# Start of a two-layer transformer kernel: raw weights by another queue, keys first, idle matmuls before the first max tile, a new order of steps

## The chip, the cores and the metric

The kernel runs on all 8 cores of one Trainium2 chip. The metric is the device time in microseconds of the slowest core. Each core works on 4 of the 32 batches; no core sends anything to another.

## The reference

The input x is 32 x 512 x 256. Two pre-norm layers follow one another; each adds an attention and a feed-forward result to x.

```python
def layer0_attention(x):                # 16 heads of 16, one common key and value head
    q = (x @ w_q.T).reshape(B, S, 16, 16); k = x @ w_k.T; v = x @ w_v.T
    attn = softmax(einsum('bshd,btd->bhst', q, k) * softmax_scale)
    return einsum('bhst,btd->bshd', attn, v).reshape(B, S, D) @ w_out.T
def layer0_ffn(x):                      # x and kernel scaled, cast to fp8, multiplied, scaled back
    ...
def layer1_attention(x):                # 16 heads with keys and values of their own
    scores = einsum('bhqd,bhkd->bhqk', q, k) / 4 + alibi_bias     # -inf above the diagonal
    return softmax(scores) @ v @ w_out.T
def layer1_ffn(x):
    lilora = up_aux @ (lora_up @ (lora_down @ down_aux))
    return x @ W.T + b + x @ lilora.T
x = x + layer0_attention(layernorm(x)); x = x + layer0_ffn(layernorm(x))
x = x + layer1_attention(layernorm(x)); x = x + layer1_ffn(layernorm(x))
```

## The kernel before

Each core runs layer 0 (`layer_mqa`, L196) and layer 1 (`layer_causal`, L972) over its 4 batches in one program. Every engine has one instruction stream, and its order is written out by hand: the string `ORDER` (L76) lists steps, a word each, `3*max` three times, and a `+` behind the name of a step of layer 1. `joint_order` (L167) turns the words into steps (layer, batch c, kind, number k), counting up batch and number of each kind; each engine walks through the whole list and takes what is its own. In the functions `sync`, `tensor`, `scalar`, `vector` and `gpsimd` of the two layers, `body(c, kind, k)` issues a step's instructions for that engine, with semaphore waits. So an instruction that waits holds all later steps of its engine, and moving a word moves the step on all engines at once. A step (c, k) is written below as kind(c, k).

The steps that matter here:

- load_x(c): SyncE (SP) loads x. stat1(c, 0 to 3): VectorE takes mean and variance of a 128-row part. norm1(c): GpSimd (POOL) makes the reciprocal deviation (L673 to L678), then x is normalised (L688) on VectorE if the step stands in the set `ON_VECTOR`, otherwise on POOL.
- xt(c, 0 and 1): TensorE transposes the normalised x (L503), ScalarE copies it out (L642) and VectorE or POOL makes a lower part, so that a number is a sum of two (cut_x; L851 for the first batch).
- qk(c, 0 and 1), kv(c), v(c): TensorE's projections, six matmuls each for qk and kv (L510, L518). split_qk and split_kv split queries and keys into two parts (L694, L696), load_q and load_k put them into the operands `q_op` and `k_op` by DMA (L405, L384).
- max(c, 0 to 63): a scores tile on TensorE (L442) into one of 3 PSUM banks, of which VectorE takes the row maximum (L800). split(c, k), m(c, k), load_m(c, k): the maxima are split, transposed (L487 and below) and loaded as two more rows of `q_op`, so that exp(c, ..) computes scores less the maximum (L455) and ScalarE takes the exponential (L576) into `probs`. pv multiplies with the values (L475).
- weights(0, 0 and 1), cut+, clear+: split weights are prepared on VectorE and POOL; POOL's `late_weights` counts six steps, for which m(0,0) and the first exp wait (L487, L574).
- raw+: SP issues eight raw weights of layer 1 into the `probs` buffer, which stands empty until the first exp (L1109 to L1117), and the ALiBi rows q_aux and k_aux (L1118, L1119). lora+: TensorE waits for all eight (L1225) and multiplies the LoRA factors (L1226 to L1231) with copies by ScalarE in between (L1385, L1387); VectorE adds the result to W (L1605) and splits it (L1500, L1502). park+: SP stores the split weights to memory (2.5 MB) until layer 1 begins.

Before the change the order of the start is: SP issues x(0), the first weights, other constants, the raw weights, q_aux, k_aux, load_x(1), load_q. POOL clears both halves of `q_op` (L906), then does norm1(0)'s part and clears v_first (L1734). TensorE waits for the first weights, then xt, xt, qk, kv, qk, v, lora, max. VectorE's list has xt, xt, qk, stat1(1, 0 and 1), weights(0,1), split_kv(0), the other stat1(1), the LoRA weights, max. m(0,0) follows max 18, the first exp follows 32 max tiles.

Of the kernel before, what the change touches and what calls it, by code (L numbers as in the profile page):

```python
# [81 lines left out]
load_res max 2*exp v 2*exp|split_qk|max max norm1 max cut_x 3*exp max cut_x pv 2*load_q 2*exp|max max stat1 split_qk
exp pv max m 2*exp|max exp split_kv exp pv exp 2*max exp max split max otr 2*exp max exp max pv m 2*max 3*exp pv max
exp 2*xt 2*exp 2*max exp load_k pv 2*max|exp load_k max exp pv stat1 exp load_m max exp load_m exp max exp pv max
2*exp max exp 2*max exp pv max exp 2*max split exp pv 2*exp otr cut_ont m 2*max|exp stat1 max qk otr 2*max exp max
exp pv exp max stat1 max exp kv exp 2*max ont 2*max exp ont exp max v split exp max 2*load_q exp 2*max exp max exp m
max exp cut_ont exp max stat1 pv max exp max qk out max exp norm1 max exp stat2 out pv exp split_qk exp load_m max
exp max 2*pv stat2 exp 2*stat2 max load_x exp norm2 over max split max exp pv otr 2*max|exp exp load_m max pv exp
exponent max exp 2*max m 2*load_q pv xt exp max exp otr magic fp8 max xt 2*exp|max load_m max 3*exp max pv max 2*exp
pv 2*cut_x max exp 2*max 2*exp ft split load_k 2*max exp pv max load_res max 2*exp m 2*exp|max ffn otr 2*max exp max  # L90
exp load_k exp split_qk load_m 2*exp|max pv exp finish 2*exp|max max pv 2*exp|max qk exp split split_kv max exp
2*load_q max exp max pv 3*exp 3*max exp pv load_m kv 2*max|exp pv m 2*max exp max ffn exp 2*max exp otr exp 3*max
exp finish ont cut_ont ont exp max exp load_m 2*max exp 2*pv exp max split store 3*exp 2*max exp max out m stat2
2*max stat2 exp max out cut_ont norm2 2*load_q over exp max load_k max 2*exp pv load_k max exp v exp max exp stat2
max exp pv exp split_qk max exp stat2 load_m qk max otr split stat1+ 3*max 2*exp pv magic m exp fp8 3*max|exp finish
cut_ont norm1+ exponent exp max 2*pv exp load_x+ 2*exp cut_x+ 3*max otr exp max pv exp max load_m exp max pv exp max
split 2*exp max stat1+ exp 2*max pv max 2*exp finish max exp 2*load_q exp m pv cut_ont exp 2*max ft 2*max 2*exp
stat1+ exp 2*max exp pv 2*exp|max ffn cut_x+ max exp ont exp max ffn otr max split exp pv exp stat1+ max 2*exp 2*max
exp pv exp max split_qk+ m 2*max|exp exp max norm2 pv exp 2*max 2*xt+ exp max over exp max otr load_m load_res 2*exp
max exp max pv exp 3*max exp pv max exp split exp ont 3*exp|max pv 2*max|exp m pv 2*exp|max out pv max 2*exp max otr  # L100
qk+ 3*exp|max stat2 pv exp max out qk+ stat2 exp 2*max 2*exp 2*stat2 exp pv split load_m pv m first+ exp qk+ store
stat1+ split_qk+ qk+ 3*exp exponent 2*v+ exp stat1+ 4*exp stat1+ exp fp8 pv 2*exp stat1+ split_qk+ max+ exp magic
max+ 2*exp ft max+ aux+ exp max+ pv 2*max+ exp ffn otr load_x+ pv split_qk+ norm1+ 2*max+|exp ffn max+ exp 2*max+
xt+ 2*exp 2*max+|exp max+ finish max+ exp xt+ max+ pv finish split+ 2*max+|exp max+ m+ 2*exp|max+ max+ 2*pv cut_x+
3*max+ pv max+ send+ pv otr cut_x+ load_m cut_ont max+ ont otr 3*max+ ont split_qk+ cut_ont qk+ max+ load_op+
2*max+|exp+ exp+ out 2*max+ 2*stat2 qk+ max+ stat1+ split+ exp+ stat1+ max+ out stat1+ exp+ max+ m+ load_m exp+
send+ max+ 2*stat2 max+ stat1+ load_op+ exp+ split_qk+ qk+ max+ norm2 2*exp+|max+ v+ 2*max+ exp+ exponent 2*max+
split_qk+ pv+ v+ clear+ max+ magic qk+ max+ exp+ pv+ exp+ split+ exp+ fp8 over max+ exp+ max+ norm1+ max+ exp+ pv+
ft m+ 2*max+ pv+ send+ xt+ 2*max+|exp+ max+ load_op+ 2*max+ ffn exp+ 2*max+ exp+ max+ exp+ ffn 2*max+ split+ pv+
max+ m+ otr+ split_qk+ xt+ send+ max+ exp+ 2*max+ 2*exp+ 2*max+ load_op+ load_res cut_x+ 3*exp+ finish 3*max+  # L110
2*exp+|max+ exp+ pv+ qk+ finish max+ store max+ aux+ exp+ 2*max+ otr+ max+ split+ cut_x+ exp+ max+ exp+ split_qk+
pv+ max+ exp+ 2*max+ m+ exp+ 2*max+ cut_ont+ exp+ max+ send+ pv+ load_x+ 2*exp+|max+ max+ exp+ max+ pv+ max+ 2*exp+
2*max+ stat1+ split_qk+ max+ ont+ qk+ load_op+ split_qk+ exp+ stat1+ exp+ max+ stat1+ 2*max+ load_op+ exp+ max+
stat1+ 3*exp+ max+ exp+ max+ load_op+ exp+ max+ pv+ load_op+ pv+ split+ max+ exp+ 3*max+ m+ max+ pv+ send+ 2*max+
cut_ont+ otr+ v+ qk+ max+ exp+ max+ norm1+ otr+ split_qk+ qk+ ont+ cut_x+ store max+ 2*exp+ max+ pv+ exp+ 2*max+ pv+
exp+ split+ max+ out+ exp+ max+ pv+ exp+ 2*max+ exp+ xt+ load_x+ 2*max+ stat2+ max+ exp+ max+ v+ max+ m+ exp+ send+
xt+ stat2+ 3*max+ exp+ out+ 2*max+ split+ norm2+ late+ pv+ 2*max+|exp+ load_res+ exp+ pv+ m+ max+ exp+ load_op+ max+
send+ exp+ cut_x+ max+ exp+ max+ load_op+ pv+ exp+ 3*max+ exp+ norm2+ ft+ otr+ max+ exp+ 2*max+ otr+ max+ load_op+
exp+ bias+ max+ pv+ stat2+ 3*max+ split+ 2*exp+ max+ qk+ stat2+ split_qk+ load_op+ exp+ 3*max+ m+ max+ exp+ max+
send+ pv+ 2*max+|exp+ 2*exp+ 3*max+ ft+ exp+ max+ cut_ft+ load_res+ 2*max+ exp+ pv+ 3*max+ pv+ split+ 2*pv+ max+  # L120
ffn+ 2*max+ 2*exp+ bias+ ffn+ exp+ 2*max+ 2*exp+ max+ cut_ft+ exp+ m+ max+ 2*exp+ send+ 2*max+ otr+ max+ exp+ 2*max+
# [1801 lines left out]
```

## Time and profile before

| what | us |
|---|---|
| median of 3 runs | 546.87 (546.73 to 568.49) |
| profiled execution | 544.32 |
| its span, slowest core (3) | 542.1 |
| spans of the 8 cores | 528.2 to 542.1 |
| TensorE busy | 492.3 (91% of the span) |
| VectorE busy | 404.5 (75%) |
| ScalarE busy | 305.1 (56%) |
| POOL busy | 224.1 (41%) |

### The profile page before, as it was taken

Reading aid. Unit: us, or ns where it says so; the run is one execution under the profiler, and the core shown is the slowest. Engines: PE = TensorE matmul, PEld = TensorE weight load, DVE = VectorE, ACT = ScalarE, POOL = GpSimd, SP = SyncE. Lnnn points to the kernel's source line nnn. Section 1 sums busy time; section 2 is a strip of 40 time slices with the busy share of each in tenths; the row PEclk is TensorE's granted clock in tenths of the full one; section 3 lists DMA queues with packets and bytes.
Section 4 is the critical chain, followed back from the end, with each engine's and each line's share of the span. In section 5 each row is a group of like instructions: output and inputs, shape, how many; then the busy total and the mean of one; then the engine's idle time right before and its main releaser. Section 6 shows DMA issues by size and latency. Waiting matters only on the chain.

```text
span 542.1 us, 10242 instructions; the slowest of 8 cores (528.2 to 542.1 us)
## 1 busy us (share of the span) xinstructions
PE 492.3 (91%) x3424; PEld 279.6 (52%) x3424; DVE 404.5 (75%) x1129; ACT 305.1 (56%) x576; POOL 224.1 (41%) x265
## 2 busy tenths in 40 slices
PE   0568999999999999999999979999999999999974
PEld 0324434345544453445644754656755676566664
DVE  5169679779789889897668877786787768886253
ACT  1201286787478866986685515675555565574620
POOL 7049311225582718474582453531627121502403
PEclk9955699899999999999999977999999999999997
DMA  4803660314130163236899784356913157401111
GB/s 117 208 15 59 241 112 3 61 41 60 56 60 3 42 113 50 50 131 115 109 117 160 95 98 59 128 125 75 119 42 48 26 85 117 48 2 42 42 39 39
DMA packets 29963, 42.69 MB, mean 79 GB/s; under 512 B 3990, under 2 KB 18604, under 8 KB 29644
## 3 DMA queue, kind: packets, MB, share of 16 engines
q1 hardware_dynamic: 29656, 41.78, 42.7%
q8 instruction: 27, 0.44, 0.4%
q10 hardware_dynamic: 256, 0.26, 0.3%
q14 instruction: 24, 0.20, 0.2%
HBM read 15.03 MB, written 6.95 MB: 41 GB/s over the span
## 4 chain that ended last, share of the span: by engine, by line
PE 69%; DVE 15%; issue 4%; POOL 4%; SPq 3%; DMA 2%; ACT 2%; ACTq 0%; DVEq 0%; POOLq 0%
PE ps_pv L475 9%; PE ps_rest L1277 8%; PE ps_pv L1299 7%; PE ps_max L442 7%; DVE maxima L800 6%; PE ps_rest L455 6%; PE ps_rest L1309 6%; PE ps_max L1249 6%; PE ps_rest L1340 3%; PE ps_rest L510 2%; DMA xin<-in_x 2%; PE ps_rest L531 2%; SPq L1117 2%; PE ps_rest L1271 2%; PE ps_rest L1325 1%
## 5 line engine op out<-in xcount | busy, mean ns | idle before, releaser
L800 DVE TENSOR_REDUCE maxima<-ps_max 128x1 f32<-128x512 f32 x256 | 160.5, 681 | 29.0 <-PE ps_max L442 28.5
L576 ACT ACTIVATE probs<-ps_rest 128x512 f32<-128x512 f32 x256 | 136.1, 600 | 33.7 <-PE ps_rest L455 32.7
L1617 DVE CUSTOM_DVE_ANT_0 ps_max<-ps_max,mask 128x512 f32<-128x512 f32 (+3 forms) x256 | 120.7, 513 | 34.9 <-PE ps_max L1249 33.0
L442 PE MATMUL ps_max<-k_op,q_op 62*128 62x512 f32 x256 | 106.0, 490 | 9.2 <-DVE maxima L800 4.0
L1398 ACT ACTIVATE probs<-ps_rest 128x512 f32<-128x512 f32 x160 | 87.1, 604 | 47.6 <-PE ps_rest L1277 43.8
L455 PE MATMUL ps_rest<-q_op,k_op 64*128 64x512 f32 x256 | 94.5, 450 | 0.0
L1249 PE MATMUL ps_max<-k_heads,q_op 62*128 62x512 f32 (+3 forms) x256 | 80.3, 383 | 6.2 <-DVE maxima L1617 5.3
L1277 PE MATMUL ps_rest<-q_op,k_heads 64*128 64x512 f32 (+3 forms) x256 | 75.4, 375 | 0.0
L442 PEld LDWEIGHTS ps_max<-k_op,q_op 62*128 62x128 f32 x256 | 46.3, 199 | 48.6 <-DVE maxima L800 33.6
L475 PE MATMUL ps_pv<-probs,v_op 128*32 128x512 f32 x512 | 68.2, 610 | 0.0
L455 PEld LDWEIGHTS ps_rest<-q_op,k_op 64*128 64x128 f32 x256 | 42.2, 186 | 37.1 <-ACT probs L576 17.8
L1249 PEld LDWEIGHTS ps_max<-k_heads,q_op 62*128 62x128 f32 x256 | 42.2, 187 | 36.9 <-DVE maxima L1617 25.0
L1277 PEld LDWEIGHTS ps_rest<-q_op,k_heads 64*128 64x128 f32 x256 | 41.4, 191 | 0.0
L1617 DVE DVE_READ_ACCUMULATOR2_ANT maxima<- 128x1 f32 x256 | 35.9, 140 | 0.0
L1556 POOL TENSOR_SCALAR qparts<-qf 128x512 fp32r<-128x512 f32 x13 | 8.1, 626 | 55.5 <-issue 32.0
L673 POOL TENSOR_SCALAR neg_mean<-meanvar 128x4 f32<-128x4 f32 x8 | 1.6, 197 | 63.4 <-DVE meanvar L832 46.7
L1271 PE MATMUL ps_rest<-identb,maskb 64*128 64x128 bf16 x192 | 27.6, 225 | 0.0
L1340 PE MATMUL ps_rest<-xT,w_qk 128*128 128x512 f32 x96 | 25.7, 406 | 0.0
L1527 POOL TENSOR_SCALAR neg_mean<-meanvar 128x2 f32<-128x2 f32 (+1 forms) x12 | 2.3, 192 | 53.0 <-DVE meanvar L1657 53.0
L1299 PE MATMUL ps_pv<-probs,v_first 128*32 128x512 f32 (+3 forms) x256 | 23.5, 469 | 0.0
L1299 PE MATMUL ps_pv<-probs,v_op 128*32 128x512 f32 (+3 forms) x256 | 22.9, 462 | 0.5 <-ACT oT L1409 0.5
L475 PEld LDWEIGHTS ps_pv<-probs,v_op 128*32 128x32 f32 x512 | 10.9, 108 | 18.5 <-issue 13.2
(176 smaller groups left out, 772.5 us busy)
## 6 DMA issues: line engine op xcount, KB each, us to landing
q_op<-qparts SPq DMA_DIRECT2D x48, 128.0 KB, 4.6
q_op<-qparts SPq DMA_DIRECT2D x24, 256.0 KB, 6.5
k_heads<-qparts SPq DMA_DIRECT2D x24, 256.0 KB, 7.6
w_parts<-k_heads SPq DMA_DIRECT2D x1, 2560.0 KB, 10.1
xin<-in_x SPq DMA_DIRECT2D x4, 512.0 KB, 4.1
xres<-in_x SPq DMA_DIRECT2D x4, 512.0 KB, 4.6
x_mid<-xo SPq DMA_DIRECT2D x4, 512.0 KB, 4.7
xin<-x_mid SPq DMA_DIRECT2D x4, 512.0 KB, 6.0
```

Of the source, the lines that this page charges most:

```text
L442: pe.matmul(ps_max[:, bank("max", c, k), :], q_op[rows, cp, h % HALF, i * P:(i + 1) * P], k_op[rows, cp, :], start=True, stop=True).then_i ...
L455: pe.matmul(ps_rest[:, bank("exp", b, p), :], k_op[at:at + KB, par, T * P:(T + 1) * P], q_op[at:at + KB, par, s % HALF, :], start=True, st ...
L475: mm = pe.matmul(ps_pv[VW * j:VW * (j + 1), q0:q0 + nq], v_op[:, cp, T, 0, :], probs[:, (NT * n + T) % RING, j, 0:nq], start=(T == 0), sto ...
L576: act.activation(probs[:, n % RING, j, :], ps_rest[:, bank("exp", b, p), :], ACT.Exp).then_inc(ps_out["exp"], 1)
L800: dve.tensor_reduce(at, ps_max[:, bank("max", c, k), :], AX.X, ALU.max).then_inc(ps_out["max"], 1)
L1249: pe.matmul(ps_max[:, bank("max", c, k), 0:keys], q_op[rows, cp, h % HALF, i * P:(i + 1) * P], k_op[rows, cp, h % HALF, 0:keys], start=Tru ...
L1271: pe.matmul(blocks[:, 0:gap + 1:gap, queries], maskb[rows, half, :], identb[rows, at:at + HALF_ROWS].unsqueeze(1).to_broadcast([HALF_ROWS, ...
L1277: mm = pe.matmul(whole[:, block_at * P:block_at * P + nq], k_op[at:at + KB, par, head, T * P:(T + 1) * P], q_op[at:at + KB, par, head, q0: ...
L1299: mm = pe.matmul(ps_pv[VW * j:VW * (j + 1), q0:q0 + nq], v_op[cp][:, T, quad * QUAD + j, :], in_probs(len(GROUPS) * n + group, T, j), star ...
L1340: mm = pe.matmul(ps[:, :], w_qk[:, wp, kt, k * P:(k + 1) * P], xT[:, xp, kt, :], start=(n == 0), stop=(n == len(TERMS) - 1))
L1398: act.activation(probs[:, m % RING, row, :], ps_rest[:, bank("exp", b, p), :], ACT.Exp).then_inc(ps_out["exp"], 1)
L1617: dve.tensor_tensor_reduce(row, row, mask[:, S - keys:S], 1.0, LOWEST, ALU.add, ALU.max, at).then_inc(ps_out["max"], 1)
```

## The change

- TensorE gets 36 idle steps `warm`, bf16 matmuls of zeros into the third max bank: 27 ahead of xt(0,0), 2 ahead of xt(0,1), 3 ahead of qk(0,0), 2 ahead of kv(0), 1 before and 1 after lora, and 2 more at each of two places inside lora. The zeros lie in the output buffer `xo`, which VectorE clears as its first instruction. The wait for the first weights moves from TensorE's start to xt(0,0). `fill` and `keep` are in the code with a count of 0.
- The eight raw weights are issued by ScalarE's queue as its first step, after x(0) has landed. SP's raw step keeps only q_aux and k_aux, and stands behind load_x(3), ahead of park.
- POOL clears the first half of `q_op` at the start; the second half is the new step `zero`, behind split_kv(0).
- split_kv(0) moves from VectorE to POOL, and `ON_VECTOR` goes from 20 to 16 entries, some of them others.
- ORDER is new throughout. At the start, SP's list is load_q(0,0), load_k(0,0), load_x(1), load_q(0,1), load_q(0,2), load_k(0,1), load_x(2), load_m(0,0). VectorE has norm1, weights(0,0), xt, xt, qk, lora, 3 max, stat1(1,0), 4 max, stat1(1,1), ..., stat1(1,3) after max 11, a split of queries after max 13, weights(0,1) after max 14, cut_x(1,0) (POOL's before) after max 19, split(0,0) after max 23. POOL has norm1(0), split_kv(0), zero, cut+, norm1(1), clear+, weights(0,1), cut_x(1,1). TensorE has xt, xt, qk, kv, qk, lora, max; v(0) and xt(1,0) after max 16, xt(1,1) after max 22, m(0,0) after max 25, kv(1) after max 29 and the first exp after 32. Later on, max tiles and exps lie within 7 places of where they were on TensorE, other steps move by some tens.

The diff, cut to its core (the new ORDER is given as far as its first words):

```diff
-norm1 weights 2*xt qk cut_x split_qk kv qk raw+ clear+ v norm1 cut_x 2*stat1 weights split_kv cut_x 2*stat1 lora+
-6*max split_qk max xt 3*max cut+ max cut_x 2*max load_x 3*max xt max split max 2*load_q max m 8*max kv 2*max load_k
...
+5*warm norm1 warm load_q load_k 3*warm split_kv zero warm load_x 3*warm load_q 4*warm load_q cut+ load_k load_x
+load_m load_q 2*warm load_m 2*load_k load_q norm1 3*warm load_m warm load_q warm load_m warm 2*load_q load_m 2*warm
+load_x raw+ clear+ weights xt 2*warm xt park+ 3*warm qk 2*warm kv qk warm lora+ warm 3*max stat1 4*max stat1 3*max
+stat1 max load_m max stat1 max load_q load_res max cut_x 2*split_qk cut_x max weights 2*max v xt 3*max cut_x 2*max
+cut_x max xt max split 2*max split_kv m 4*max kv max split_qk max stat1 max split 3*exp norm1 2*max load_k exp qk
...
-WARM, FILL, KEEP = 0, 0, 0
+WARM, FILL, KEEP, LORA_WARM = 36, 0, 0, 2
...
+    idle = xo.rearrange("p t d -> p (t d)").bitcast(BF16)[:, 0:BANK + P]
...
     def tensor(pe):
-        pe.wait_ge(first_in, N_FIRST)
+        pe.wait_ge(idle_ready, 1)
+
+        def warm_up(n):
+
+            for _ in range(n):
+                pe.matmul(ps_max[:, MAX_BANKS - 1, :], idle[:, BANK:BANK + P], idle[:, 0:BANK], start=True, stop=True,
+                          skip_group_check=True).then_inc(parked["warmed"], 1)
+            parked["warm"] += n
...
             wait_bank(pe, "max", c, k)
+            if (c, k) == (0, MAX_BANKS - 1):
+                pe.wait_ge(parked["warmed"], parked["warm"])
...
             elif kind == "xt":
+                if c == 0 and k == 0:
+                    pe.wait_ge(first_in, N_FIRST)
...
+        dve.memset(idle[:, :], 0.0).then_inc(idle_ready, 1)
         dve.memset(minus_half[:, :], -0.5).then_inc(ready0, 1)
...
-        for par in range(2):
+        def clear_queries(par):
+
             pool.memset(q_op[:, par, :, :].rearrange("p h s -> p (h s)").bitcast(F32), 0.0).then_inc(q_clear, 1)
+
+        clear_queries(0)
         pool.wait_ge(ready0, 1)
...
         def body(c, kind, k):
+            if kind == "zero":
+                clear_queries(1)
...
     def sync(sp):
-        def load_raw():
...
-            for name, place in places.items():
-                sp.dma_start(place, consts[name]).then_inc(raw_in, 16)
+        def load_raw_aux():
+
             sp.dma_start(q_aux, consts["q_aux"]).then_inc(aux_raw, 16)
             sp.dma_start(k_aux, consts["k_aux"]).then_inc(aux_raw, 16)
...
         def lora():
 
             pe.wait_ge(raw_in, 16 * 8)
             pe.matmul(ps_pv[0:4, 0:D], lora_down[:, :], down_aux[:, :], start=True, stop=True).then_inc(lora_pe, 1)
+            parked["warm_up"](LORA_WARM)
             pe.wait_ge(lora_act, 1)
             pe.matmul(ps_pv[0:50, D:2 * D], lora_up[:, :], lora1[:, :], start=True, stop=True).then_inc(lora_pe, 1)
+            parked["warm_up"](LORA_WARM)
             pe.wait_ge(lora_act, 2)
...
     def scalar(act):
+        def load_raw():
+
+            act.wait_ge(ahead["x_loaded"], 16)
...
+            for name, place in places.items():
+                act.dma_start(place, consts[name]).then_inc(raw_in, 16)
```

## Rows read from the trace of the kernel before

**Rows 1.** The cores: span and mean granted clock, slowest and quickest.

```profile
core 3: 542.1 us, clock 0.940
...
core 5: 528.2 us, clock 0.961
```

**Rows 2.** Windows on core 3: window, length, engines' busy time, granted clock, DMA share, GB/s.

```profile
core 3: us, PE busy (x) PEld busy (x) DVE busy (x) ACT busy (x) POOL busy (x), PEclk, DMA share, GB/s
4.00:14.00 10.00, 1.67 (x8) 1.57 (x8) 6.25 (x16) 0.48 (x1) 7.10 (x7) 1.00 0.53 110
26.00:60.00 34.00, 26.11 (x55) 12.22 (x56) 25.06 (x49) 3.03 (x6) 21.07 (x23) 0.50 0.30 61
29.26:33.82 4.56, 2.96 (x6) 1.20 (x5) 4.27 (x15) 0.38 (x1) 0.00 (x0) 0.50 0.02 8
33.82:35.68 1.86, 0.00 (x0) 0.00 (x0) 1.78 (x5) 0.00 (x0) 1.46 (x3) 0.50 0.22 57
38.12:45.11 6.99, 5.88 (x12) 2.84 (x12) 6.96 (x11) 0.60 (x1) 6.55 (x7) 0.50 0.06 19
40.88:43.29 2.41, 1.94 (x6) 0.88 (x4) 2.38 (x4) 0.60 (x1) 2.23 (x3) 0.50 0.00 0
...
100.00:150.00 50.00, 49.20 (x322) 23.84 (x319) 42.36 (x90) 37.23 (x73) 23.23 (x35) 1.00 0.30 59
```

**Rows 3.** Timeline, core 3, to the first max tile: start, duration, engine, line, [wait <-releaser].

```profile
13.58 3.27 SPq L1117 DMA_DIRECT2D probs<-in_W1T  x1
...
27.58 1.01 PE L1226 MATMUL ps_pv<-probs 100*4 100x256 f32 x2 [5.48 <-DMA probs<-in_W1T]
...
31.64 0.41 DVE L694 TENSOR_SCALAR kparts<-kvf 32x512 fp32r<-32x512 f32 x1
...
32.79 1.79 SPq L384 DMA_DIRECT2D k_op<-kparts  x3
...
36.50 4.13 PE L442 MATMUL ps_max<-k_op,q_op 62*128 62x512 f32 x7 [3.81 <-DMA k_op<-kparts]
...
37.30 3.68 DVE L800 TENSOR_REDUCE maxima<-ps_max 128x1 f32<-128x512 f32 x6 [1.62 <-PE ps_max L442]
```

**Rows 4.** Timeline, core 3, the start.

```profile
0.72 6.96 POOL L906 MEMSET q_op<- 128x4096 f32 x2 [0.29 <-POOLq L1905]
...
4.30 1.41 DVE L827 BATCH_NORM_STATS2 stats<-xin 128x6 f32<-128x256 f32 x4 [1.44 <-DMA xin<-in_x]
...
5.81 0.38 DVE L832 BATCH_NORM_AGGREGATE meanvar<-stats 128x2 f32<-128x6 f32 x4
...
9.28 1.80 POOL L1734 MEMSET v_first<- 128x2048 f32 x1
...
9.43 2.76 DVE L688 TENSOR_SCALAR xin<-xin,neg_mean,rstd 128x256 f32<-128x256 f32 x4 [3.24 <-POOL rstd L678]
...
14.17 1.46 DVE L851 TENSOR_TENSOR xT<-ps_rest,xT 128x512 fp32r<-128x512 f32 x2
...
15.78 2.90 PE L510 MATMUL ps_rest<-xT,w_qk 128*128 128x512 f32 x6 [1.50 <-DVE xT L851]
...
20.18 1.56 PE L510 MATMUL ps_rest<-xT,w_qk 128*128 128x512 f32 x6
20.38 0.59 ACT L634 ACTIVATE kvf<-ps_rest 32x512 f32<-32x512 f32 x1 [1.07 <-PE ps_rest L518]
```

**Rows 5.** The tile xin to 64 us: ns min/median/max, first to last start.

```profile
L688 DVE TENSOR_SCALAR xin<-xin,neg_mean,rstd x4: 396/400/1797, 9.4 to 11.8; 128x256 f32<-128x256 f32 x4
L688 POOL TENSOR_SCALAR xin<-xin,neg_mean,rstd x4: 553/554/554, 36.0 to 37.6; 128x256 f32<-128x256 f32 x4
```

**Rows 6.** Timeline, core 1: the last raw weight's issue, and LoRA's first matmuls.

```profile
11.84 0.47 SPq L1117 DMA_DIRECT2D probs<-in_W1T  x1
...
22.74 0.59 PE L1226 MATMUL ps_pv<-probs 100*4 100x256 f32 x2 [0.44 <-DMA probs<-in_W1T]
```

**Rows 7.** Window on core 1: the LoRA chain.

```profile
22.73:26.04 3.31, 2.35 (x8) 0.92 (x8) 0.00 (x0) 0.77 (x3) 0.00 (x0) 1.00 1.09 114
```

**Rows 8.** Timeline, core 5: its first max tiles.

```profile
28.82 1.61 PE L442 MATMUL ps_max<-k_op,q_op 62*128 62x512 f32 x3 [0.92 <-DMA k_op<-kparts]
```

More of the change, by code:

```diff
@@ L82 @@
[L82 to L121, printed above, removed]
@@ new lines @@
+cut_ont 2*max|exp max split 2*exp|exp|max finish pv exp max m max load_x+ exp max 2*out stat2 pv exp stat2 2*max exp
+max exp pv cut_ont stat2 v 2*max 4*exp 2*max exp max exp stat2 load_m max otr qk 2*max 2*exp max split exp pv norm2
+max exp over 2*exp 2*max exp pv exponent m max exp 2*max exp split_qk exp pv load_res max exp magic 2*exp|max 3*exp
+stat1+ max pv exp max load_q exp stat1+ max 2*exp stat1+ max pv otr pv max fp8 2*exp max split ft exp 2*max exp pv
+max norm1+ exp cut_ont max exp cut_x+ max m pv stat1+ exp finish max exp max cut_x+ max pv finish 2*exp|max ffn
@@ new lines @@
+load_m otr 2*exp|max max exp pv exp max ont xt+ split 2*max 2*exp m max exp cut_ont exp 2*max exp pv exp load_q
+split_qk+ 2*max xt+ otr exp 2*max exp max exp ffn exp max pv ont exp max first+ max load_m exp split exp max pv max
+2*exp 2*max|exp exp pv 3*exp|max pv exp 2*max m out max exp 2*max exp qk+ 2*exp 2*max stat1+ stat2 exp stat2 aux+
+max exp out split_qk+ qk+ norm2 exp max stat1+ 2*exp over exp magic 2*pv stat2 store v+ stat2 split_qk+ exp otr qk+
+exponent qk+ 3*exp stat1+ v+ m split pv exp load_m exp fp8 2*exp pv 2*exp stat1+ exp 3*max+ split_qk+ exp pv 2*exp
@@ new lines @@
+2*max+ exp max+ ft pv exp max+ norm1+ exp 2*max+ ffn max+ 3*exp ffn pv max+ exp finish 2*max+ exp pv 2*exp 2*max+
+exp max+ split+ pv 2*exp load_x+ finish 2*max+ pv otr max+ exp 2*max+ xt+ m+ pv exp max+ load_op+ send+ 2*max+ otr
+xt+ 2*cut_x+ pv 2*max+ ont otr 3*max+ ont 2*max+ split_qk+ qk+ max+ exp+ 2*max+ 2*exp+ out cut_ont 2*max+ cut_ont
+qk+ stat1+ max+ exp+ split+ 2*max+ exp+ out max+ stat2 exp+ max+ 2*stat2 exp+ qk+ exp+ stat2 stat1+ 2*max+ stat1+
+split_qk+ exp+ norm2 v+ 2*max+ exp+ m+ max+ exponent max+ stat1+ send+ magic v+ pv+ max+ clear+ max+ fp8 over max+
@@ L146 @@
 )
-ONCE = ({"weights": 2, "warm": WARM, "fill": FILL}, {"raw": 1, "clear": 2, "lora": 1, "cut": 1, "park": 1, "first": 1, "aux": 2, "late": 1, "keep": KEEP})
+ONCE = ({"weights": 2, "warm": WARM, "fill": FILL, "zero": 1}, {"raw": 1, "clear": 2, "lora": 1, "cut": 1, "park": 1, "first": 1, "aux": 2, "late": 1, "keep": KEEP})
 MAX_BANKS, REST_BANKS = 3, 4
```

100 lines of the change are left out of this document (71 added, 29 removed).

## The prediction

> **What bounds the kernel now.** I read four views in this order. First the cores: the slowest is core 3, 542.1 us long, the quickest is core 5, 528.2 us, and both run the same program [rows 1]. The profiled execution took 544.3 us, so 2.2 us lie outside the span; the sum is made against 544.3 and carried over at the end. Then the windows, to see which engine fills each stage [rows 2]. From 100 to 150 us TensorE is busy 49.20 of 50 us: there the exps run beside the max tiles and TensorE is the bound. From 26 to 60 us it is another kernel: the granted clock is 0.50, the lower of its two levels (1.2 GHz), ScalarE does 3.03 us of work, and only max tiles run. In 38.12 to 45.11 VectorE is busy 6.96 of 6.99 us, so the max phase is paced by VectorE, at 3.68 us for 6 row maxima or 0.61 us each [rows 3]. Third, the waits up to the first max tile, in the timeline, and fourth the start before them, step by step, which the change rebuilds [rows 4].
>
> Two things are late there. Keys: the normalise waits for the reciprocal deviation, which waits for POOL's 6.96 us of clears. LoRA weights: TensorE stands 5.48 us for the last raw weight W1T, issued by SP at 13.58 us with an issue of 3.27 us and landed at 27.58, 14.0 us later. Behind it on TensorE stands max tile (0,0), which runs at 36.50, and the first row maximum starts at 37.30 [rows 3]. That number is what the change works on.
>
> **The change, part by part: keys.** Only the first clear (half of 6.96 us) stays ahead of the reciprocal, so POOL is ready at about 4.2 us and the reciprocal waits only for the mean and variance, done at 5.81 + 0.38 = 6.19, where before it waited to 0.72 + 6.96 = 7.68; the same 1.75 us of POOL work (7.68 to the normalise's start at 9.43) ends at 7.9 [rows 4]. The four normalises take 2.76 us beside POOL's 1.80 us clear of v_first [rows 4]; undisturbed ones take 0.40 us each [rows 5]. The clear moves behind, so 1.6 us: 9.5. From there to the first lower part is 14.17 - (9.43 + 2.76) = 1.98, giving 11.5; the two lower parts, 1.46 and a gap of 0.15, give 13.1. Six qk matmuls took 2.90 us cold and 1.56 later [rows 4], 0.48 and 0.26 each. Warmed, they end at 14.7; two idle matmuls (0.26 each, as an estimate from the same row) make 15.2, kv 16.7, ScalarE's copy of 0.59 17.3.
>
> The split of the keys moves from VectorE, where it takes 32.79 - 31.64 = 1.15 us [rows 3], to POOL. I have no row of this pair on POOL: the low bound is VectorE's 1.15, the high one 2.38, which a pair on VectorE takes beside POOL in 40.88 to 43.29 [rows 2]. The normalise takes 0.55 on POOL against 0.40 [rows 5], which would make 1.6; I take 2.0, as semaphores come on top: 19.3. From the issue of the key loads to the first max tile is 36.50 - 32.79 = 3.7 [rows 3]: max tile at 23.0.
>
> **LoRA.** The raw weights go to ScalarE's queue, behind x(0), which lands at 4.30 [rows 4]: eight issues of about 0.5 us (0.47 for W1T on core 1 [rows 6]), so the last begins at about 8.5. On core 1 W1T landed 22.74 - 11.84 = 10.9 us after its issue [rows 6], on core 3 after 14.0: landing at 19.4 to 22.5. I take 19.5, since core 3's 14.0 holds a stalled issue of 3.27. TensorE is free at about 18.5, after one more qk (1.56) and one idle matmul. The chain of LoRA matmuls and copies took 3.31 us at full clock [rows 7], and four idle ones add 1.0: 23.8. VectorE's fold and cut, 1.86 us in 33.82 to 35.68 [rows 2], end at 25.7, and then the first row maximum starts. So 37.3 - 25.7 = 11.6 us earlier (8.6 with the late landing).
>
> By the Trainium skill ("DMA: Bandwidth & Descriptors", Issuing engines are not separate DMA queues) transfers issued by different engines share the same 16 DMA engines, and only issue time is saved. By that rule the landing would not come forward by more than the issue does: 13.58 to 8.5, or 5.1 us, which puts it at 22.5, the first maximum at 28.7 and the time at 543.8 instead of 540.8. The row from 4 to 14 us, engines 0.53 busy and 110 GB/s, leaves room for both readings.
>
> **What is given back.** First, VectorE's work that lay in the waits of the start: stat1 of the second tile, weights(0,1), and a split pair that was POOL's. In 29.26 to 33.82 VectorE did 4.27 us of such work while TensorE's LoRA chain set the pace [rows 2]. It now stands among the row maxima, on the engine that paces them: -4.3. Some of it may fall into VectorE's waits for TensorE in that phase (it is busy 25.06 of 34 us), so the bound is 0 to 4.3; I take all. Second, pairs on VectorE beside a busy POOL: 2.38 against 1.15, 1.2 each. POOL now has the second clear, the cut of the LoRA weights and three more steps inside this phase. None to three pairs may meet them; I take one, -1.2.
>
> By the Trainium skill ("SBUF — State Buffer", SBUF: two separate sides) VectorE and GpSimd share a port pair that one instruction holds to its end while the other is blocked. Rows 1.80 against 0.40 for one normalise agree; by the rule all three pairs are blocked, -3.6, and the time would be 2.4 us longer than forecast.
>
> Third, the waits that move. m(0,0) goes on TensorE from behind max 18 to behind max 25, and waits for late_weights from POOL, whose work begins only when stat1(1,3) is done, after 12 maxima: about 9 us after the first (12 x 0.61 and the stats), then 13 us of POOL work (1.75, the 2.2 of four normalises and the weights pair, and more, about the 6.55 busy of 6.99 shown [rows 2]). VectorE reaches split(0,0) after 24 maxima and the added work, some 20 us. So the wait is near 0, at most 2; I take 0. Queued behind it would be max 26 and all else on TensorE. On SP, q_aux and k_aux and the two loads move behind load_x(3), where the 2.5 MB park follows; the next consumer is load_m(1,1), tens of microseconds later. That cover is worth nothing if the park is late. The idle matmuls themselves stop at the first max tile: seven of them stand on the chain and are counted above, and the 27 ahead of xt fit before 9.5 (27 x 0.26 = 7.0 from about 1.4, or 13.0 if all run at 0.48).
>
> Fourth, the clock. Nothing keeps TensorE busy inside the VectorE-paced phase, as in before, where it was busy 26.11 of 34 us and stayed at 0.50 [rows 2]. So I take no gain there. At full level, the six matmuls of a qk or kv between the tiles would save 6 x 0.22 = 1.3 us each, two of them 2.7: bounds 0 to 2.7.
>
> Fifth, the rest of the order. The dense stage is bound by TensorE, whose work is unchanged. Cores with one order differ there: core 5's first max tile ran at 28.82 [rows 8], leaving 528.2 - 28.8 = 499.4; core 3's left 505.6. So 7.7 us of the 13.9 between them came from the start and was carried through to the end, and 6.2 from elsewhere. I take the start's gain as carried 1:1, and new order at 0, within 6.2 either way.
>
> **Sum.** 544.3 - 11.6 + 4.3 + 1.2 = 538.2 for the profiled execution. The median of the runs shown is 546.87, 2.6 above the profiled one; so 540.8 us.
>
> **Rivals.** (a) The start gives all it can. VectorE's moved work falls into its waits and POOL does not meet it: 544.3 - 11.6 = 532.7; with the clock up in the max phase 530.0. Plus 2.6 gives 533 to 535. For it: VectorE's idle 8.9 of 34 us. Against it: in 38 to 45 us it had none.
>
> (b) The raw weights are no earlier in effect. ScalarE takes SP's stalls: two issues of 3.27 instead of 0.5 put W1T's issue at 14.0 and its landing 14.0 later at 28.0; plus 4.3 and 1.9 the first maximum is at 34.2. ScalarE's xT copies stand behind the issues, but the keys still come sooner. Gain 3.1, less the 5.5 given back: 546.7, plus 2.6 gives 549. For it: SP's row of 3.27; against it: core 1's issue of 0.47.
>
> (c) Slower than before: the idle matmuls do not lift the clock, and they stand ahead of real work. At 0.48 each, 27 end at 14.4 instead of xt's 9.5 (4.9 late); two qk and the kv cost 1.3 more each (3.9), the seven idle ones on the chain 0.22 more each (1.5), and the LoRA chain 2.9 more, as on core 3 from 27.58 to the fold at 33.82 [rows 2, 3]. It decides when these delays together pass 6.1 us, which takes away 11.6 - 5.5. In full they are 13.2, less 1.0 of TensorE's slack ahead of LoRA (18.5 to 19.5): 544.3 + 12.2 - 6.1 = 550.4, plus 2.6 gives 553. Against it: the clock rose by itself between 15.78 and 20.18 us, with less work in front.
>
> **How the numbers follow.** Likeliest, with its terms within their bounds, 536 to 546: 0.62, forecast 540.8. (a) 0.24, (b) 0.09, (c) 0.05. The range of 8 in 10 leaves out (c) and the far ends: 531 to 549. About 2% is what a measurement of this kernel can tell from no change; 2% below 546.87 is 535.9, above it 557.8. Faster: (a), and a little of the likeliest, 0.26. Slower: (c) with worse order on top, 0.06. Same: 0.68.
>
> **What would show it.** Profile after: idle matmuls from about 1.4 us, xt at about 9.5, LoRA's first matmul at about 19.5 with a wait of about 1 for DMA, the first row maximum at about 25.7; the granted clock full until then and 0.50 in the max phase; VectorE above 0.9 busy there; dense stage unchanged at 98% TensorE. The forecast is wrong if ScalarE shows an issue of 2 to 3 us (b), xt runs after 13 us (c), the clock stays up through the first 60 us (a), or m(0,0) waits for late_weights by more than 2 us.

## The result and the profile after

| | before | after |
|---|---|---|
| median of the runs, us | 546.87 | 526.93 (523.86 to 529.52) |
| ratio of the runs | | 0.963, interval 0.956 to 0.970 |
| profiled execution, us | 544.32 | 529.52 |
| mean span of the 8 cores, us | 535.3 | 520.4 |

Times and ratios of runs, here and below, leave out the runs in which a die fell into a slower state with a lower granted clock. The kernel is 20 us faster; 6 were forecast, and 526.9 lies below the range. The cores after, slowest and quickest (answer to [rows 1]):

```profile
core 2: 527.7 us, clock 0.925
...
core 4: 517.0 us, clock 0.940
```

Every core is shorter, and the mean clock is not higher (0.941 over the cores against 0.950). Where the time went is seen first by four milestones and the end. The lines below give, for layer 0's exps on ScalarE and layer 1's row maxima on VectorE, the first and last start; before on core 3:

```profile
L576 ACT ACTIVATE probs<-ps_rest x256: 569/597/673, 62.9 to 289.8; 128x512 f32<-128x512 f32 x128
...
L1617 DVE CUSTOM_DVE_ANT_0 ps_max<-ps_max,mask x256: 272/508/734, 276.5 to 499.2; 128x512 f32<-128x512 f32 x64, 128x256 f32<-128x256 f32 x64
```

And after, on core 2:

```profile
L602 ACT ACTIVATE probs<-ps_rest x256: 569/598/703, 64.7 to 290.3; 128x512 f32<-128x512 f32 x128
...
L1665 DVE CUSTOM_DVE_ANT_0 ps_max<-ps_max,mask x256: 288/508/734, 274.1 to 484.7; 128x512 f32<-128x512 f32 x64, 128x256 f32<-128x256 f32 x64
```

The last exp of layer 0 stands at 290 in both. The row maxima of layer 1 take 222.7 us before and 210.6 after. Read in the same way on all eight cores, as means:

| us | first row maximum | first exp | last exp of layer 0 | last row maximum of layer 1 | end |
|---|---|---|---|---|---|
| before | 33.5 | 58.9 | 286.3 | 493.5 | 535.3 |
| after | 30.5 | 62.4 | 285.5 | 478.0 | 520.4 |

The start is 3 us earlier at the first row maximum, 3.5 us later at the first exp, and level after layer 0. The gain is made in layer 1, where the forecast had put nothing. Most of it, 9.1 us, lies in one stretch: from the 65th to the last row maximum of layer 1 every core takes 157.1 us before and 148.0 after, within 0.1, at full clock throughout.

What became of the start (answers to [rows 3, 4]), on core 2:

```profile
1.25 7.56 PE L436 MATMUL ps_max<-xo 128*128 128x512 bf16 x27 [1.25 <-DVE xo L791]
...
10.94 4.49 ACTq L1425 DMA_DIRECT2D probs<-in_wv1T  x1
...
15.98 0.65 ACTq L1425 DMA_DIRECT2D probs<-in_W1T  x1
16.68 1.09 ACT L668 ACTIVATE xT<-ps_rest 128x512 fp32r<-128x512 f32 x2 [14.46 <-issue]
17.30 1.29 DVE L878 TENSOR_TENSOR xT<-ps_rest,xT 128x512 fp32r<-128x512 f32 x2 [4.24 <-ACT xT L668]
18.74 2.90 PE L532 MATMUL ps_rest<-xT,w_qk 128*128 128x512 f32 x6 [3.78 <-DVE xT L878]
...
26.63 0.59 PE L1256 MATMUL ps_pv<-probs 100*4 100x256 f32 x2
...
31.16 1.10 PE L462 MATMUL ps_max<-k_op,q_op 62*128 62x512 f32 x3 [0.92 <-DMA k_op<-kparts]
32.90 1.87 DVE L827 TENSOR_REDUCE maxima<-ps_max 128x1 f32<-128x512 f32 x3
```

ScalarE took SP's stalled issues: one lasted 4.49 us, and its xT copies stood behind it until 16.68. Then qk ran at the lower clock all the same (2.90). On core 4 the longest issue took 1.14 us:

```profile
10.49 0.62 ACTq L1425 DMA_DIRECT2D probs<-in_W1T  x1
...
15.21 1.64 PE L532 MATMUL ps_rest<-xT,w_qk 128*128 128x512 f32 x6 [0.23 <-DVE xT L878]
...
26.52 1.88 DVE L827 TENSOR_REDUCE maxima<-ps_max 128x1 f32<-128x512 f32 x3
```

There the first row maximum stands at 26.5, near the forecast's 25.7. Over the cores it is 30.5. The stages (answers to [rows 2]), core 2:

```profile
32.00:60.00 28.00, 20.84 (x44) 9.89 (x43) 27.09 (x49) 2.01 (x4) 21.34 (x23) 0.50 0.25 62
...
100.00:150.00 50.00, 49.16 (x327) 23.34 (x325) 44.61 (x92) 38.49 (x75) 22.30 (x28) 1.00 0.44 120
340.00:480.00 140.00, 138.98 (x1301) 93.80 (x1301) 111.55 (x452) 86.76 (x165) 49.41 (x65) 1.00 0.45 80
```

The max phase is VectorE's (27.09 of 28.00) at half clock, as forecast, and the moved work lengthens it: from the first row maximum to the first exp 31.9 us against 25.4. In layer 1, before on core 3:

```profile
340.00:490.00 150.00, 147.31 (x1311) 95.06 (x1311) 115.75 (x465) 88.88 (x168) 50.19 (x64) 1.00 0.45 74
```

TensorE is busy 98 to 99% in both at full clock, so by this view it is the bound in layer 1. Yet it issues 1301 matmuls in 140 us after and 1311 in 150 before: its busy time per matmul fell by 5%, from 112.4 to 106.8 ns. A busy share near 100% does not fix the time that the work takes.

### The profile page after: what moved, and what is told of

It reads as the page before. It is cut to its first block, busy times and chain, and to the rows that moved or that the text cites. A ratio compares the mean times of both kernels' runs of the same rounds, so it can differ in the third digit from the quotient of the medians.

```text
span 527.7 us, 10323 instructions; the slowest of 8 cores (517.0 to 527.7 us)
## 1 busy us (share of the span) xinstructions
PE 491.6 (93%) x3464; PEld 279.7 (53%) x3464; DVE 402.8 (76%) x1120; ACT 303.3 (57%) x576; POOL 232.9 (44%) x275
## 4 chain that ended last, share of the span: by engine, by line
PE 74%; DVE 13%; POOL 4%; issue 3%; DMA 3%; ACTq 2%; ACT 1%; DVEq 0%; POOLq 0%
PE ps_pv L495 9%; PE ps_pv L1331 8%; PE ps_rest L1309 8%; PE ps_rest L475 7%; PE ps_max L462 7%; PE ps_rest L1341 6%; PE ps_max L1281 6%; DVE maxima L827 5%; PE ps_rest L1372 4%; PE ps_rest L553 3%; PE ps_rest L532 2%; ACTq L1425 2%; PE ps_rest L1303 2%; PE ps_rest L1357 2%; PE ps_rest L540 2%
## 5 line engine op out<-in xcount | busy, mean ns | idle before, releaser
L827 DVE TENSOR_REDUCE maxima<-ps_max 128x1 f32<-128x512 f32 x256 | 160.6, 681 | 18.7 <-PE ps_max L462 18.3
L1444 ACT ACTIVATE probs<-ps_rest 128x512 f32<-128x512 f32 x160 | 86.0, 608 | 42.2 <-PE ps_rest L1309 38.4
L1281 PE MATMUL ps_max<-k_heads,q_op 62*128 62x512 f32 (+3 forms) x256 | 76.1, 375 | 3.5 <-DVE maxima L1665 3.1
L1309 PE MATMUL ps_rest<-q_op,k_heads 64*128 64x512 f32 (+3 forms) x256 | 74.3, 372 | 0.0
L495 PE MATMUL ps_pv<-probs,v_op 128*32 128x512 f32 x512 | 70.4, 622 | 0.0
L1372 PE MATMUL ps_rest<-xT,w_qk 128*128 128x512 f32 x96 | 27.8, 431 | 0.0
L1639 POOL TENSOR_SCALAR o_cols<-o_half 128x512 fp32r<-128x512 f32 x10 | 6.2, 623 | 39.5 <-issue 25.5
L720 POOL TENSOR_SCALAR kparts<-kvf 32x512 fp32r<-32x512 f32 x4 | 2.4, 612 | 44.4 <-ACT kvf L660 44.4
```

Of the source, the lines that this page charges most:

```text
L495: mm = pe.matmul(ps_pv[VW * j:VW * (j + 1), q0:q0 + nq], v_op[:, cp, T, 0, :], probs[:, (NT * n + T) % RING, j, 0:nq], start=(T == 0), sto ...
L827: dve.tensor_reduce(at, ps_max[:, bank("max", c, k), :], AX.X, ALU.max).then_inc(ps_out["max"], 1)
L1281: pe.matmul(ps_max[:, bank("max", c, k), 0:keys], q_op[rows, cp, h % HALF, i * P:(i + 1) * P], k_op[rows, cp, h % HALF, 0:keys], start=Tru ...
L1309: mm = pe.matmul(whole[:, block_at * P:block_at * P + nq], k_op[at:at + KB, par, head, T * P:(T + 1) * P], q_op[at:at + KB, par, head, q0: ...
L1372: mm = pe.matmul(ps[:, :], w_qk[:, wp, kt, k * P:(k + 1) * P], xT[:, xp, kt, :], start=(n == 0), stop=(n == len(TERMS) - 1))
L1444: act.activation(probs[:, m % RING, row, :], ps_rest[:, bank("exp", b, p), :], ACT.Exp).then_inc(ps_out["exp"], 1)
```

## The experiments

Theory 1: the gain is the order of layer 1, and the start is worth nothing. Theory 2: TensorE's time hangs on which tile follows which. The rival to both is the start.

**Two hybrids cut at layer 0's last exp.** A list of steps taken from one kernel up to a step is followed by what is left, in the order of the other; each step runs on the engine that its own kernel chose. So a hybrid takes over the choice of engines with the order. The lines give the edits in words.

```diff
-ORDER = before                      # layer1_after
+ORDER = before up to exp(3, 63); then the other steps as in after
-ORDER = after                       # layer1_before
+ORDER = after up to exp(3, 63); then the other steps as in before
```

> The kernel before up to its last exp of layer 0, and from there the steps of the changed kernel in its order (with its choice of engine for them). Theory 1, the gain lies in the order of layer 1: from the last exp of layer 0 to the end the traces have 249.0 us before and 234.9 after, mean of the cores, so about 14 us less than before: 533 us (530 to 537). Rival, the gain is the earlier start: 547, as before.

> The changed kernel up to its last exp of layer 0, and from there the steps in the order of before. Theory 1, the gain lies in the order of layer 1: 527 + 14 = 541 us (537 to 545). Rival, the gain is the earlier start with its idle matmuls: 527, as the changed kernel.

Measured: layer1_after 529.5 us, ratio to before 0.966 (0.957 to 0.974); layer1_before 558.5, ratio 1.019 (1.013 to 1.025). The milestones of layer1_after on its slowest core (0):

```profile
L574 ACT ACTIVATE probs<-ps_rest x256: 567/597/672, 61.3 to 290.0; 128x512 f32<-128x512 f32 x128
...
L1615 DVE CUSTOM_DVE_ANT_0 ps_max<-ps_max,mask x256: 286/506/733, 275.1 to 483.6; 128x512 f32<-128x512 f32 x64, 128x256 f32<-128x256 f32 x64
```

Layer 0 ends at 290.0, as in the kernel before, and layer 1's maxima take 208.5 us instead of 222.7. The order of layer 1 with its choice of engines, without anything of the new start, brings most of the gain. layer1_before lost more than was expected. On its slowest core (5) layer 1's maxima take 235.5 us:

```profile
L601 ACT ACTIVATE probs<-ps_rest x256: 567/598/668, 64.4 to 297.1; 128x512 f32<-128x512 f32 x128
...
L1664 DVE CUSTOM_DVE_ANT_0 ps_max<-ps_max,mask x256: 273/508/734, 279.0 to 514.5; 128x512 f32<-128x512 f32 x64, 128x256 f32<-128x256 f32 x64
```

Most of the surplus lies around the joint and not in the order behind it. On the mean of the cores layer 0 ends 8.7 us later than in the changed kernel, and between the first and the 65th row maximum of layer 1 the granted clock stands at its lower level for 30.3 us, against 9.6 in the kernel before. Behind that, on the two cores that run at full clock from the 65th to the last row maximum, that stretch takes 157.4 us, as in the kernel before (157.1); in layer1_after it takes 148.5, as in the changed kernel (148.0).

**The start.** Three edits of the changed kernel, again in words: no idle matmuls; raw weights on SP again; the whole start of before.

```diff
-WARM, FILL, KEEP, LORA_WARM = 36, 0, 0, 2     # no_idle
+WARM, FILL, KEEP, LORA_WARM = 0, 0, 0, 0
-                act.dma_start(place, consts[name]).then_inc(raw_in, 16)     # raw_sp
+            sp.dma_start(place, consts[name]).then_inc(raw_in, 16)          # behind SP's constants
-ORDER = after                       # start_before
+ORDER = before up to exp(0, 0); then the other steps as in after, without warm and zero
```

> The changed kernel without its 40 idle matmuls. Theory 1, the start is worth little: first row maximum within 2 us of 30.5 (mean of the cores), as qk ran at half clock (2.90 us) on five of eight cores in spite of them: 527 us within 3. Rival, the idle matmuls bring the clock and with it the gain: LoRA chain, qk and kv at half clock, 4 to 7 us later, 531 to 534.

> The changed kernel with its eight raw weights issued by SyncE behind the constants, as before, and not by ScalarE. Theory 1: ScalarE's xT copies no longer stand behind the issues, so qk starts at about 13 and not at 14.5 to 18.7; LoRA waits for W1T to 23 to 28 as before; the two take each other's place: first row maximum within 2 us of 30.5, and 527 us within 3. Rival, the queue is what brings the gain: first maximum back at 33.5 or later, and 531 or more.

> The start of before (clears, raw weights on SyncE, no idle matmuls, keys split on VectorE) up to the first exp, and from there every step in the changed order, layer 0 and layer 1. Theory 1, the new start is worth nothing by the end, as the first exps come at 58.9 us before and 62.4 after (mean of the cores) and the work that this start leaves open is done later: 527 us within 3. Rival, the 3.5 us by which the old start reaches the first exp earlier are kept: 523 or less. Third, the new start does carry the layer behind it: 531 or more.

Measured: no_idle 527.3 us, ratio 0.967 (0.958 to 0.976), first row maximum at 29.4; raw_sp 528.5, ratio 0.969 (0.962 to 0.977), first row maximum at 32.0; start_before 527.1, ratio 0.960 (0.951 to 0.968). None differs from the changed kernel (0.963) by more than the intervals. Mean spans over the runs are 521.0, 521.9 and 518.8 us against 519.5. So the idle matmuls and the queue of the raw weights, which give the change its name, are worth at most a few microseconds, and the old start under the new order of the rest is as fast. In raw_sp the first qk runs at full clock on seven of eight cores (1.63 or 1.64 us, in the changed kernel on three); it starts at 13.0 to 15.6 us, as ScalarE's copies do not stand behind the issues, against 14.5 to 18.7. But there TensorE waits 2.3 to 8.3 us for W1T on seven cores. start_before on its slowest core (0):

```profile
L574 ACT ACTIVATE probs<-ps_rest x256: 568/598/703, 61.2 to 286.6; 128x512 f32<-128x512 f32 x128
...
L1615 DVE CUSTOM_DVE_ANT_0 ps_max<-ps_max,mask x256: 286/508/736, 270.4 to 484.4; 128x512 f32<-128x512 f32 x64, 128x256 f32<-128x256 f32 x64
```

Mean spans of the profiled executions give the shares, each step one hybrid further: before 535.3, layer 1's order 522.5 (12.8 less), layer 0's order too 519.8 (2.7 less), the new start too 520.4 (0.6 more). Over all runs the mean spans are 537.4, 522.4, 518.8 and 519.5: 15.0 less, 3.6 less and 0.7 more.

**Which tile follows which.** A max tile and an exp tile read 62 or 64 of TensorE's 128 rows. In the trace after, around 101 us on core 2, tiles of the two kinds start in pairs:

```profile
101.03 0.49 PE L475 MATMUL ps_rest<-q_op,k_op 64*128 64x512 f32 x1
101.03 0.50 PE L462 MATMUL ps_max<-k_op,q_op 62*128 62x512 f32 x1
101.36 0.38 PE L475 MATMUL ps_rest<-q_op,k_op 64*128 64x512 f32 x1
101.37 0.39 PE L462 MATMUL ps_max<-k_op,q_op 62*128 62x512 f32 x1
101.59 0.39 PE L475 MATMUL ps_rest<-q_op,k_op 64*128 64x512 f32 x1
101.91 1.06 PE L495 MATMUL ps_pv<-probs,v_op 128*32 128x512 f32 x8
```

By the code's row slices, an exp of layer 0 behind an exp on the same 64-row half starts 0.335 us after it (median of 39 on core 3, before), a max tile behind an exp, nearly always on the other half, 0.007 us (median of 153; a quarter of them 0.22 or more). To price this by itself, the idle matmuls were cut to 64 rows, once all on one half and once in turn; both versions write two banks in turn.

```diff
-                pe.matmul(ps_max[:, MAX_BANKS - 1, :], idle[:, BANK:BANK + P], idle[:, 0:BANK], start=True, stop=True,
+                at = HALF_ROWS * (0)            # idle_one_half; in idle_both_halves (turn % 2)
+                pe.matmul(ps_max[:, 1 + turn % 2, :], idle[at:at + HALF_ROWS, BANK:BANK + P], idle[at:at + HALF_ROWS, 0:BANK],
```

> The changed kernel with its idle matmuls reading 64 rows instead of 128, all from the lower half, to price what TensorE does with neighbours on one half. Both theories: as long as over 128 rows, 27 of them about 7.5 us (0.21 each at full clock, 0.43 at half), and 527 us within 5.

> The same with each idle matmul on the other half than the one before it. Theory 2b, neighbours on opposite halves overlap: 27 of them in 4 to 5 us. Rival, the halves don't matter: about 7.5 us, as on one half.

The block on core 0, on one half:

```profile
1.24 11.70 PE L439 MATMUL ps_max<-xo 64*128 64x512 bf16 x27 [1.24 <-DVE xo L794]
```

and on both in turn:

```profile
1.24 4.63 PE L439 MATMUL ps_max<-xo 64*128 64x512 bf16 x27 [1.24 <-DVE xo L794]
```

Neighbours on opposite halves run side by side: they start 0.000 us apart and the next pair 0.427 later, where on one half each takes 0.427. That is shown. The whole blocks, 4.63 and 11.70 us, differ by more than this, as the clock differs too: in turn the trace records the first rise of the granted clock at 4.1 to 6.9 us, and on the five cores where this leaves some of the block the starts of the pairs close up from 0.427 to 0.216; on one half they stay 0.427 apart to the end of the block on all cores, and the first rise stands at 20.0 to 22.5 us. So the expectation of 7.5 us for one half was a miss. Core 0, on one half, shows the first qk still at the lower clock and the second at the higher:

```profile
17.50 2.90 PE L535 MATMUL ps_rest<-xT,w_qk 128*128 128x512 f32 x6
...
22.65 1.54 PE L535 MATMUL ps_rest<-xT,w_qk 128*128 128x512 f32 x6
```

By the Trainium skill ("TensorEngine Tiling (Array Packing)", Key Properties) row tiles of 64 can execute in parallel, and a change of the tiling mode drains TensorE. The trace agrees with the first; for the second it shows the pv matmul over 128 rows that starts 0.32 us after the exp at 101.59 above, not beside it, and the 64-row tile behind a last pv matmul, which starts 0.522 us after it (median on every core, before and after, from 100 to 250 us). The times, 525.0 and 528.2 us in one run each, are those of the changed kernel. How much of the gain it explains was tried by exchanging neighbouring exp and max steps.

```diff
-exp max                     # at 93 places of before (pairs_up), where it makes neighbours on opposite halves;
+max exp                     # at 29 of after (pairs_down), 72 and 31 in layer 1 of after (looser, tighter)
```

> The kernel before with 93 swaps of one exp step with the max step next to it on TensorE, so that neighbours of the two kinds on opposite 64-row halves rise from 422 to 544 (the changed kernel has 460). Theory 2, TensorE runs two neighbouring tiles on opposite halves side by side and the new order has more of them: 122 more at about 0.2 us each (0.34 from exp to exp on one half, 0.11 from exp to max on opposite halves in the trace of before) make 24 us less, 523 us (515 to 532). Rival, the gain is less waiting for VectorE and ScalarE, whatever the halves: 547 within 4, as each step moves by one place only.

> The changed kernel with 29 such swaps the other way, so that opposite neighbours fall from 460 to 422, the count of before. Theory 2: 38 fewer at 0.2 us make 8 us more, 535 us (531 to 539). Rival: 527 within 3.

> The changed kernel with 72 exchanges of an exp step of layer 1 with the max step next to it in the list (none moves by more than two places), chosen to set tiles of one half behind one another: opposite neighbours in layer 1 fall from 201 to 126. Theory 2b, TensorE's time depends on its order, since tiles on opposite 64-row halves overlap and a matmul over all rows waits for both: counting starts by the times between starts that the two traces show, without any wait for other engines, layer 1's TensorE steps take 191.5 us in the changed order, 194.8 in that of before and 200.3 in this. Measured stretches are 1.25 of such counts (47.5 to 38.1), so 11 us more: 538 us (533 to 542). Rival, the time is set by waits for the other engines, to which one or two places mean little: 527 within 3.

> The changed kernel with 31 exchanges of exp and max steps of layer 1 the other way (at most two places): the count of theory 2b falls from 191.5 to 189.2, so 2.9 us less: 524 us (521 to 527). Rival: 527 within 3, or slower, as tiles come later than their readers expect.

Measured: pairs_up 540.6 us, ratio 0.987 (0.979 to 0.994), a gain of 7 where 24 was expected; pairs_down 528.1, ratio 0.963, no change where 8 more was expected (its 29 places all lie in layer 0); looser 531.1, ratio 0.974 (0.965 to 0.982), 4 to 6 slower where 11 was expected; tighter 526.4, ratio 0.965, no change where 3 less was expected. The sign holds where many pairs are made or broken, but a count of pairs doesn't give the size. Looser's loss stands at full clock: from the 65th to the last row maximum of layer 1 seven of its cores take 153.9 us without any time at the lower level, against 148.0.

**The tiles of layer 1 against all the rest.** The two orders of layer 1's max and exp steps among themselves differ by at most 3 places. They were exchanged alone.

```diff
-layer 1's max and exp steps, among themselves, as in before     # tiles_after: the kernel before
+layer 1's max and exp steps, among themselves, as in after
-layer 1's max and exp steps, among themselves, as in after      # tiles_before: the changed kernel
+layer 1's max and exp steps, among themselves, as in before
```

> The kernel before, in which only layer 1's max and exp steps stand among themselves in the order of the changed kernel (none moves by more than 3 places among them); all else of the order, the start, the engines and the places of the full-height steps are those of before. Theory 2b, TensorE's time hangs on which tile stands behind which: its count for batches 1 to 3 of layer 1 falls from 127.2 to 125.0, where the changed kernel has 122.0 and is 9 us shorter: 4 us less, 543 us (540 to 546). Rival 2c, the places of the full-height steps (pv, transposes, projections) bring the gain: 547 within 2.

> The changed kernel, in which only layer 1's max and exp steps stand among themselves in the order of before (none moves by more than 3 places among them). Theory 2b: the count for batches 1 to 3 rises from 122.0 to 126.3: 4 to 7 us more, 531 to 534. Rival 2c, the places of the full-height steps bring the gain: 527 within 2.

Measured: tiles_after 553.4 us, ratio 1.012 (1.008 to 1.016): 6 us slower, where a gain was expected. tiles_before 538.9, ratio 0.986 (0.980 to 0.993): 12 us slower than the changed kernel, where 4 to 7 was expected. Part of tiles_after's loss stands beside the clock. Between the first and the 65th row maximum of layer 1 it is at the lower level for 18.3 us on the mean of the cores, against 9.6 before, and behind that for 7.3 more, against none. Core 0 of tiles_after (0.74 and 0.75 in the third column from the end), and the second window on core 3 of before:

```profile
320.00:340.00 20.00, 16.14 (x100) 9.33 (x100) 15.35 (x41) 6.93 (x12) 6.44 (x8) 0.74 0.60 78
340.00:360.00 20.00, 19.14 (x138) 11.74 (x134) 11.60 (x48) 11.58 (x21) 8.39 (x8) 0.75 0.35 111
```

```profile
340.00:360.00 20.00, 19.45 (x182) 11.67 (x182) 16.23 (x67) 13.33 (x26) 7.22 (x7) 1.00 0.41 142
```

From the 65th to the last row maximum, on cores at full clock throughout, tiles_after takes 159.0 us (one core) against 157.1 before, and tiles_before 158.0 (four cores) against 148.0. So the new tile order brings nothing with the other steps in their old places, and with the old tile order the new places lose the whole gain of this stretch. Rival 2c falls as the only cause, and theory 2b's count falls as a measure, as its sign is wrong once. The new tile order and the new places of the other steps bring the gain together; the choice of engines was not tried apart from them. Layer 1's max tiles on TensorE (busy time, mean ns, idle time ahead of them and what ended it) show a part of that; before:

```profile
L1249 PE MATMUL ps_max<-k_heads,q_op 62*128 62x512 f32 (+3 forms) x256 | 80.3, 383 | 6.2 <-DVE maxima L1617 5.3
```

after:

```profile
L1281 PE MATMUL ps_max<-k_heads,q_op 62*128 62x512 f32 (+3 forms) x256 | 76.1, 375 | 3.5 <-DVE maxima L1665 3.1
```

tiles_after:

```profile
L1251 PE MATMUL ps_max<-k_heads,q_op 62*128 62x512 f32 (+3 forms) x256 | 83.7, 396 | 8.5 <-DVE maxima L1619 8.0
```

tiles_before:

```profile
L1282 PE MATMUL ps_max<-k_heads,q_op 62*128 62x512 f32 (+3 forms) x256 | 78.4, 377 | 8.7 <-DVE maxima L1666 8.0
```

Idle time in which TensorE waits for a max bank that VectorE has not read yet is 5.3 before, 3.1 after and 8.0 in each mixture, on the slowest core of each (3, 2, 0 and 7). A reckoning from all TensorE starts gives an estimate of the rest: each kind of neighbour pair (half or all rows, shape, kind of step) is priced at the 20th percentile of the time between its starts over the first five kernels below, and what lies above is called waiting; much of it the view counts as busy. For the starts from the 65th to the last row maximum of layer 1, as means of the cores at full clock throughout:

| us | cores | whole stretch | price of what follows what | waiting |
|---|---|---|---|---|
| before | 8 | 157.1 | 121.8 | 35.3 |
| after | 8 | 148.3 | 116.4 | 31.9 |
| looser | 7 | 154.2 | 118.3 | 35.9 |
| tiles_before | 4 | 158.3 | 120.2 | 38.0 |
| tiles_after | 1 | 158.9 | 120.5 | 38.4 |
| layer1_before | 2 | 157.4 | 122.0 | 35.3 |
| layer1_after | 8 | 148.8 | 116.5 | 32.3 |

Of the 8.8 us in this stretch, 5.4 lie in what stands behind what on TensorE and 3.4 in waits; with the 10th, the 35th or the 50th percentile it is 6.0, 5.8 or 5.6 and 2.7, 3.0 or 3.2. This split is worked out, not tried by a run of its own. It does not say which of the exchanged places matter; that stays open. The other 3.6 us of layer 1's gain lie between its first and its 65th row maximum (64.3 us before, 60.7 after), where the lower clock level takes 9.6 us before and 4.7 after; how much of them is the clock was not separated. No version measured here is faster than the changed kernel beyond the intervals.

## Why the prediction was wrong, step by step

- **"New order at 0, within 6.2 either way"** is the step that failed. It rested on "the dense stage is bound by TensorE, whose work is unchanged" [rows 2]. Even where TensorE is busy 98% and its matmuls are the same, their time is not fixed: some overlap with their neighbours and some start late, and both hang on the order. The bound of 6.2 came from cores that ran the same order [rows 8], which can tell nothing of another order. With its choice of engines the new order was worth 12.8 us in layer 1 and 2.7 in layer 0 (15.0 and 3.6 over all runs). Layer 1 does not occur in the argument: no row from behind 150 us stands in it, although what follows layer 0's last exp takes 47% of the mean span (286.3 to 535.3) and its part of the order is new. The dense stage of layer 0 read the same after (49.16 of 50 us), so that view could not show it.
- **The first row maximum 11.6 us earlier**: 3.1 on the mean of the cores. Against core 3 of before it was to stand at 25.7; it stood at 26.5 on core 4 and 32.9 on core 2. Taking the slowest core's 37.3 as the start was one error: the mean of before was 33.5. The other was the term of eight issues at 0.5 us, 4 us in all: they took 5.3 to 11.2, with one of 2.2 to 5.7 on seven of eight cores. So the condition of rival (b), ScalarE takes over SP's stalls, did occur, and the step that named the xT copies behind the issues and called the keys sooner all the same was too kind. (The sum's own figures, 4.30 and seven issues of 0.5, put the last issue at 7.8, not 8.5.)
- **LoRA's first matmul at 19.5**: 23.7 on the mean of the cores, as before (23.6). The 3.1 us came with the keys, whose split starts at 22.1 instead of 27.3; on POOL it takes 1.96 us, as forecast. What held it before was not only POOL's clears: on core 3 VectorE stood 9.23 us for the second tile of x, ahead of the split in its list.

```profile
29.27 0.75 DVE L827 BATCH_NORM_STATS2 stats<-xin 128x6 f32<-128x256 f32 x2 [9.23 <-DMA xin<-in_x]
```

- **qk warmed to 1.56 us**: five of eight cores ran it at 2.90. The idle block on core 2 ends at 8.81, ahead of the stalled wait for xT, and qk at 18.74 takes the time of the lower clock; without any idle matmul the first row maximum comes at 29.4, not later than with them.
- **4.3 and 1.2 us given back in the max phase**: 6.5 measured, 5.5 forecast. The clock of 0.50 and VectorE as the bound there were right, and m(0,0) waits 0.29 us, within its bound of 2.
- **The start's gain is carried 1:1 to the end**: not tested as such, since nothing was left of it at the first exp. start_before reaches its first exp 3.3 us sooner than the changed kernel and ends 0.6 sooner; whether the lead is lost or spent on work that the old start leaves open was not separated.
- **The landing by another queue**: on core 4 the last raw weight was issued at 10.49 and LoRA began at 20.23 without a wait for it, against 11.84 and 22.74 on core 1 of before [rows 6]. By the Trainium skill ("DMA: Bandwidth & Descriptors", Issuing engines are not separate DMA queues) only issue time is saved by another engine. The traces do not speak against it: W1T is issued 1.5 us sooner than in raw_sp (mean of the cores), and LoRA begins 0.2 us sooner, at 23.7 against 23.9.

That the kernel became faster, as was forecast, is luck: the forecast's reasons all lie in the start, and the start is worth nothing by the end. The case with the lowest time, (a), is not what happened either: its terms all lie in the start, and they did not come.

## What to carry to other kernels

When a change replaces the order of every step, price the order in each stage by itself, in those above all that the change's words don't speak of, and don't set it to zero because the bound engine's work is the same. To find where a gain lies, cut the two orders at milestones and join the halves: two hybrids and one start put it in layer 1 here, and not in the idle matmuls and the moved queue. Compare stretches at equal granted clock, as a joint or a mixture can bring time at the lower level that belongs to neither order. An order is good as a whole: taking the tiles' part of it, which differs by three places at most, gained nothing with the old places of the rest, and leaving it out cost 12 us.
